# Null-key scores of routed attention copied into PSUM by ScalarE in place of a TensorE product with the identity

### Which function is being tuned?

```python
k = jnp.concatenate([nk, k], axis=3)      # nk: the null key of each head
v = jnp.concatenate([nv, v], axis=3)
...
sim = jnp.einsum('bghqd,bghkd->bghqk', q, k) * DIM_HEAD ** (-0.5)
sim = jnp.where(kmask[:, :, None, None, :], sim, NEG)
attn = jax.nn.softmax(sim, axis=-1)
o = jnp.einsum('bghqk,bghkd->bghqd', attn, v)
```

### What was edited?

The product with the identity goes. In its place ScalarE has an item `null_column` in each iteration, ahead of the scores of the pair and behind the exponentials of the pair before that: it copies the two columns of the pair that comes next (`NULL_LEAD` is 2 steps) into their place in that pair's PSUM bank. It waits until that bank has been read by the exponentials of the earlier pair, and until the null scores are in SBUF. The scores of a routed pair wait on TensorE for this copy, where they waited for the exponentials alone. The first of the four `nulls` is made two steps earlier. In the third layer (`l2x`) a semaphore is merged into another, which frees the one that the change needs; the instruction that waited for it waits for the same copy.

```diff
-FIRST_NULLS_AT, NULLS_AT = 14, 4
+FIRST_NULLS_AT, NULLS_AT = 12, 4
...
+NULL_LEAD = 2
+LOCAL_STEPS = UNIT_END[LOCAL_UNITS - 1]
...
         out += pair("best", i - BEST_LAG)
+        if LOCAL_STEPS <= i + NULL_LEAD < n:
+            out.append(("null_column", i + NULL_LEAD))
         out += pair("score", i)
...
                     if i >= 4 and i % 2 == 0:
 
-                        pe.wait_ge(f1["max"] if STEPS[i - 3][0] < LOCAL_UNITS else f1["exp"], i - 2)
+                        if u < LOCAL_UNITS:
+                            pe.wait_ge(f1["max"], i - 2)
+                        else:
+                            pe.wait_ge(f1["nullc"], (i - LOCAL_STEPS) // 2 + 1)
...
                         last = mm(o[:, NKV - nk:NKV], queries, xk[g][:, k0:k0 + nk])
-                        if i % 2 == 1:
-                            if routed(u)[2] == 0 and w <= 1:
-                                pe.wait_ge(*read_out(PROJ_NO[r // QUADS, "nulls"]))
-                            n0 = i - 1 - UNIT_FIRST[LOCAL_UNITS]
-                            both = ps[:, 4 + i // 2 % 2, :].rearrange("p (k n) -> p k n", k=2)[:, :, NKV]
-                            last = mm(both, ident, null_s[:, n0:n0 + 2])
                     last.then_inc(f1["score"], 1)
...
+                def null_column(i):
+
+                    if i < LOCAL_STEPS + 4:
+                        act.wait_ge(f1["max"], i - 2)
+                    else:
+                        act.wait_ge(f1["exp"], i - 2)
+                    act.wait_ge(*read_out(PROJ_NO[routed(STEPS[i + 1][0])[3] // QUADS, "nulls"]))
+                    n0 = i - LOCAL_STEPS
+                    A(ps[:, 4 + i // 2 % 2, :].rearrange("p (k n) -> p k n", k=2)[:, :, NKV], null_s[:, n0:n0 + 2],
+                      ACT.Identity).then_inc(f1["nullc"], 1)
...
                     elif item[0] == "best":
                         soft(item[1])
+                    elif item[0] == "null_column":
+                        null_column(item[1])
```

More of the change, by code:

```diff
@@ L544, in build @@
                                           "nrm", "turn", "ptc", "pv", "mixc", "cdm", "cdl", "zero", "acc", "lo",
-                                          "projca", "null", "zr", "ztp", "zt", "choose", "chose", "gqc", "oh", "clear",
+                                          "projca", "null", "nullc", "zr", "ztp", "zt", "choose", "chose", "gqc", "oh", "clear",
                                           "woc", "fold", "folda", "foldv")}
-        x2 = {k: sem(f"x2_{k}") for k in ("kv", "kc", "vc", "qp", "qc", "sc", "sub", "exp", "nrm", "pt", "ptc", "pv")}
+        x2 = {k: sem(f"x2_{k}") for k in ("kv", "kc", "qp", "qc", "sc", "sub", "exp", "nrm", "pt", "ptc", "pv")}
         f2 = {k: sem(f"f2_{k}") for k in ("up", "c1", "h", "e", "ge", "he", "dn", "bs")}
@@ L1228, in l2x @@
                     pe.wait_ge(x2["ptc"], b + 1)
-                    pe.wait_ge(x2["vc"], 1)
+                    pe.wait_ge(x2["kc"], 2)
                     mm(ps[:, b, :], v2[0:NK, b * D:(b + 1) * D], half(pt2, b)[0:NK]).then_inc(x2["pv"], 1)
@@ L1832, in l2x @@
                 V.tensor_scalar(k2, ps[:, 4, 0:B * NK], bcol("bk2"), None, ALU.add).then_inc(x2["kc"], 1)
-                V.tensor_copy(v2[0:NK, :], ps[0:NK, 5, 0:B * D]).then_inc(x2["vc"], 1)
+                V.tensor_copy(v2[0:NK, :], ps[0:NK, 5, 0:B * D]).then_inc(x2["kc"], 1)
                 lm = C("lmask").rearrange("p (t k) -> p t k", k=NK)
```

### What does the profiler show before the change?

The page is one execution under the profiler, slowest core; times in us unless marked ns, Lnnn a source line. Parts: engine busy times, 40 slices in busy tenths (PEclk is TensorE's granted clock), DMA queues, the critical chain, the costliest instruction groups (busy, mean ns, idle before and its releaser), DMA issues.

```text
span 797.7 us, 13286 instructions
## 1 busy us (share of the span) xinstructions
PE 692.6 (87%) x4349; PEld 509.9 (64%) x4349; DVE 415.8 (52%) x1218; ACT 379.6 (48%) x1150; POOL 328.9 (41%) x519
## 2 busy tenths in 40 slices
PE   6998899988897789999998899999999878766882
PEld 3654344445464668778887689899899634366772
DVE  3662979866525577778886233534434243361112
ACT  3464444445543456765555344444445434523551
POOL 0000234310001388888887146767566200005761
PEclk9698999997999899999999889999999979967996
DMA  9900112100000000000000000000000000026883
GB/s 383 402 24 1 54 50 56 53 1 1 2 1 1 1 2 1 1 2 1 1 1 2 1 1 2 1 2 1 1 1 2 0 1 0 2 77 213 253 244 119
DMA packets 11171, 39.15 MB, mean 49 GB/s; under 512 B 2032, under 2 KB 4088, under 8 KB 10464
## 3 DMA queue, kind: packets, MB, share of 16 engines
q1 hardware_dynamic: 9632, 35.29, 12.4%
q0 software_dynamic: 1472, 3.02, 1.4%
HBM read 34.93 MB, written 3.38 MB: 48 GB/s over the span
## 4 chain that ended last, share of the span: by engine, by line
PE 68%; DVE 11%; POOL 7%; ACT 6%; issue 5%; DMA 3%; SPq 0%; DVEq 0%; POOLq 0%; ACTq 0%
PE ps L714 60%; PE ps L1029 3%; PE ps L817 3%; POOL arena L2360 2%; POOL arena L2375 2%; DMA arena<-token_rows,index 1%; ACT ln L2026 1%; ACT ln L2027 1%; DVE arena L1458 1%; DVE small L1457 1%; POOL ln L2375 1%; POOL arena L2364 1%; ACT arena L2057 1%; ACT arena L2143 1%; DMA z<-in_x 1%
## 5 line engine op out<-in xcount | busy, mean ns | idle before, releaser
L714 PE MATMUL ps<-arena 128*128 128x128 f32 (+7 forms) x980 | 130.9, 346 | 26.2 <-DVE arena L1977 8.2
L714 PEld LDWEIGHTS ps<-arena 128*128 128x128 f32 (+5 forms) x980 | 101.8, 184 | 51.0 <-DVE arena L1458 12.4
L2375 POOL TENSOR_SCALAR arena<-arena,small 128x128 f32<-128x128 f32 (+1 forms) x160 | 92.3, 588 | 65.2 <-DVE small L1690 62.8
L714 PE MATMUL ps<-arena,w_1f 128*128 128x128 f32 (+3 forms) x416 | 91.3, 354 | 1.3 <-ACT arena L2177 1.0
L2336 POOL TENSOR_TENSOR arena<-arena 128x512 f32<-128x512 f32 x18 | 28.8, 1600 | 136.1 <-DVE arena L1539 136.1
L714 PEld LDWEIGHTS ps<-arena,w_1f 128*128 128x128 f32 (+1 forms) x416 | 64.4, 191 | 17.3 <-issue 12.1
L714 PE MATMUL ps<-y,shared_w 128*128 128x512 f32 x148 | 68.9, 609 | 1.9 <-DVE arena L1511 1.3
L714 PE MATMUL ps<-y,w_1f 128*128 128x256 f32 x256 | 67.8, 392 | 2.0 <-DVE ln L1656 2.0
L2409 POOL DMA_INDIRECT arena<-token_rows,index x23 | 22.4, 974 | 98.0 <-issue 98.0
L1656 DVE TENSOR_TENSOR ln<-ps,const 128x512 f32<-128x512 f32 x64 | 44.0, 687 | 31.2 <-PE ps L714 16.0
L2375 POOL TENSOR_SCALAR ln<-ln,small 128x128 f32<-128x128 f32 (+1 forms) x80 | 46.5, 592 | 25.9 <-DVE small L1690 24.5
(11 more groups left out here) (325 smaller groups left out, 1503.7 us busy)
## 6 DMA issues: line engine op xcount, KB each, us to landing
arena<-in_L SPq DMA_DIRECT2D x23, 514.0 KB, 5.0
w_1f<-in_L1f SPq DMA_DIRECT2D x1, 7168.0 KB, 30.4
arena<-expert_weights SPq DMA_DIRECT2D x8, 512.0 KB, 4.0
shared_w<-in_L SPq DMA_DIRECT2D x1, 2884.0 KB, 13.8
const<-in_const SPq DMA_DIRECT2D x1, 1437.0 KB
token_rows<-z SPq DMA_DIRECT2D x5, 256.0 KB, 2.6
null_sel<-in_null_sel SPq DMA_DIRECT2D x1, 1024.0 KB, 32.8
w_h<-in_hash SPq DMA_DIRECT2D x1, 1024.0 KB, 36.0
```

The source lines that it names most:

```text
L714: return nc.tensor.matmul(o, l, r, start=start, stop=stop, skip_group_check=True)
L2375: P.tensor_scalar(p[:, c0:c0 + m], p[:, c0:c0 + m], r, None, ALU.mult).then_inc(f1["nrm"], 1)
```

### What were the times without the change?

| | |
|---|---|
| median of 3 runs | 794.65 us (792.76 to 798.98) |
| profiled execution, its own time | 799.49 us |
| profiled execution, span | 797.7 us |
| TensorE busy | 692.6 us (87%) |
| VectorE, ScalarE, GpSimd busy | 415.8, 379.6, 328.9 us |
| mean granted TensorE clock | 0.928 |

### What was predicted before the run?

TensorE was taken to set the pace in the routed steps: 7.8 us gained less 1.3 us lost is 6.5 us, and 794.65 less 6.5 is 788.1 us, 8 times in 10 between 784 and 795 us.

### Faster or slower?

The kernel now needs 1.1% less time.

The changed kernel takes 788.13 us, the median of 8 runs (784.73 to 791.21), against 796.75 us for the kernel before in 8 runs (792.16 to 798.98). The ratio is 0.9887, with a 95% interval of 0.9857 to 0.9918: 9.0 us, or 1.1%, faster (the two medians are 8.6 us apart).

The account below looks back on a forecast made before the run.

Parts of the forecast that it names:

- 7.8 us gained on TensorE: Routed steps: each of 56 products with the identity holds back the transpose behind it by 0.14 us, 7.8 us in all.
- 1.3 us of new waits: Routed pairs: scores wait for ScalarE's copy; 4 to 6 pairs held 0.2 to 0.3 us longer, 1.3 us lost.
- The way to the other side: ScalarE's in-order copies hold most pairs 0.3 us on TensorE: 16.8 us lost, near 803.7 us; slower by over 1%: 0.08.
- nothing measurable for the earlier null scores: First null scores, made two steps earlier: claimed to have no measurable effect on the time.
- a lower clock in the first routed steps can add a few tenths: First routed steps: a lower clock could add a few tenths of a us to the 7.8 us gained.

### Why the predicted time was right, and which step was wrong

The prediction was 788.1 us; the changed kernel took 788.13 us, ratio 0.9887 (0.9857 to 0.9918), 9.0 us faster. The sum that led to it was 7.8 us gained on TensorE less 1.3 us of new waits, 6.5 us; the measured gain is 2.5 us more. That the medians agree so well is luck: the prediction started from 794.65 us, the median of three runs, and the kernel before took 796.75 us over eight, which hid most of the missing gain.

**The main cause is the TensorE time of the products with the identity.** The step said: TensorE sets the pace in the routed steps, and a product holds back the transposes behind it by 0.14 us, 56 times. That holds. With 54 of the 56 products left out and nothing put in their place, the kernel before became 6.5 us faster (ratio 0.9919, 0.9905 to 0.9932). The trace of that kernel needs 157.37 us for the stretch of these 54 pairs, where the kernel before needs 165.06 us: 7.7 us, or 0.142 us for each. That the busy time of such records (217 ns each, 16.5 us in all) is no measure of the gain was right too: TensorE's busy time fell by 8.6 us in that stretch. Two small effects offset each other behind the number. A product gave back 0.16 us of busy time and not 0.14 us, as the work behind it also packs a little closer; and of the 8.6 us TensorE gave back 0.9 us as waits.

**ScalarE's copies cost what was said.** The step took 4 to 6 pairs held for 0.2 to 0.3 us longer each, 1.3 us in all. The trace has 5 pairs held by a copy, 2.3 us in all, where the exponentials had held three pairs for 1.2 us before, so 1.1 us more; a copy takes 175 ns. Without the copies the changed kernel measured a ratio of 0.9875 against 0.9887, 1.0 us apart with overlapping intervals, and its trace is 1.05 us shorter in the same stretch (157.33 against 158.38 us). The way to the other side, in which ScalarE's order would hold most pairs by 0.3 us, did not come about: ScalarE was busy for 86.33 of 158.38 us, and the copy is listed one pair ahead of the scores that need it.

**The step that was wrong: "nothing measurable for the earlier null scores".** The change also makes the first scores of the null keys two steps earlier, and the prediction put that at nothing. With only that part of the change, one number in the schedule, the kernel before became 4.6 us faster (ratio 0.9942, 0.9929 to 0.9956). In the kernel before, TensorE stood still for 1.66 us ahead of the first null scores, and behind that gap the granted clock fell to half (1.2 GHz) for some 10 us of dense work, over the first two routed pairs, which took 9.30 us. With the null scores two steps earlier the gap is not there, the clock does not fall a second time, and the two pairs take 6.15 us. That closing the gap brings a gain through the clock, with no work moved, was shown by a kernel that fills the gap with two idle products: it became 2.8 us faster (ratio 0.9965, 0.9942 to 0.9989), its clock stayed at full, and the two pairs took 6.16 us. From the null scores to the third pair the same work took 8.46 us in its trace, against 12.72 us before. In the other direction, the changed kernel with its first null scores back in the old place had the 1.66 us gap and the second fall again, and a ratio of 0.9915 (0.9896 to 0.9934), in the middle 2.2 us behind. The page "TensorE: Matmul & The Clock Gate" of the Trainium skill, section "What's actually happening", puts it as "the default state is throttled, and activity releases the throttle"; at the start of the routed part the traces agree, with half clock behind each of the gaps of 2.00 and 1.66 us, and full clock again after some 3 and 10 us of work.

The prediction had the sign of this in hand and looked past it. It said that "a lower clock in the first routed steps can add a few tenths" to the price of the products, and took the low clock as given. It did not ask what TensorE did before the clock fell, and whether the change touches that.

**The parts against the whole.** By the middles of the ratios, 6.5 us for the products, 4.6 us for the null scores and 1.0 us back for the copies make 10.1 us; measured were 9.0 us (6.5 to 11.4 us by the interval). The traces give 7.7, 3.1 and 1.05 us, which make 9.8 us. How much of the whole the null scores bring is known only to within 2 to 5 us, since each way to measure it gave another number (4.6 us alone, 2.2 us from the changed kernel, 2.8 us by filling the gap).

The traces show a part of the reason. Here each is cut at three points that all have: the transposes of the chosen places, the scores of the third routed pair, and the last transposes of routed results.

| kernel (us) | first part | to the third pair | routed pairs | to the end |
|---|---|---|---|---|
| before | 425.7 | 40.65 | 165.1 | 166.3 |
| changed | 421.6 | 37.01 | 158.4 | 165.8 |
| before, null scores earlier | 424.1 | 37.24 | 165.1 | 169.5 |
| before, gap filled | 425.5 | 36.10 | 165.1 | 166.4 |
| before, 54 products left out | 425.7 | 40.64 | 157.4 | 168.9 |
| changed, null scores late again | 425.1 | 39.10 | 158.3 | 168.5 |
| changed, 54 copies left out | 421.2 | 36.84 | 157.3 | 164.6 |

The two middle columns hold the work that the changes touch, and they agree closely among kernels that share a part. There the null scores bring 3.4 us alone and 2.1 us from the changed kernel, and the filled gap 4.6 us. The last column is the same work in all (623 records of TensorE), and it differs by 4.9 us; the first differs by 4.5 us. Such differences are as large as the effects, and the times of whole runs hold them. Whether the changes have a part in them was not settled. It is also open why moving the null scores gains less than filling the gap in these traces; what the traces show is that the one stretch of half clock that is left lasts about 7 us with the null scores moved into it, and about 3 us with the gap filled.

### What carries over to other kernels?

Where TensorE is packed, price a small product by the time from its start to the start of the next work, and not by its busy time or by a run that repeats it. A two-column product between wider ones was worth 0.142 us, and 0.22 us behind its like. And read such a price from the stage itself: with 168 products more the kernel took 40 us longer, of which 36.9 us lay in the routed stage.

A diff that moves one small piece in a schedule can be worth a quarter to a half of the gain (2.2 to 4.6 us of 9.0 us here). Read the granted clock ahead of and behind every gap of TensorE that the move opens or closes: the gap of 1.66 us was followed by half clock that cost 4.3 us in the dense work behind it (12.72 us, against 8.46 us with the gap filled).

### What did the hardware show that was not expected?

Two idle products that fill a wait made the kernel faster (0.9965), with 1.88 us more of TensorE work.

A gap of 1.66 us was followed by a fall of the clock, with some 5 us of work between it and the gap of 2.00 us ahead of it, in all four traces that have it. In the changed kernel a later gap of 0.65 us, which ends at 451.13 us of its trace, was not.

Weight loads of 128 columns took 0.12 us each when products of two columns stood back to back (0.97 us for eight). There such a product cost 0.22 us, a little less than its two loads.
